# Feed-forward of a decoder block: rounding and clamping by conversion to int8, passes moved, maxima in halves, residual added on GpSimd

## What was changed

Tiles between the two ScalarE passes become int8, so the conversion rounds and clamps, and the clamps on VectorE and GpSimd are gone, with the constant. ScalarE now raises 2 chunks of h and VectorE 4. Block 0 goes through both passes before block 1 is raised. One silu of one column stands ahead of that, before any wait. The h3T loads are parted 1, 2 and 5 blocks, and those after the first are issued once the first has landed. The maximum is taken over 3 chunks at a time. GpSimd adds the residual.

```diff
@@ -4,6 +4,7 @@
 
 FP32 = mybir.dt.float32
 BF16 = mybir.dt.bfloat16
+INT8 = mybir.dt.int8
 INT32 = mybir.dt.int32
 ALU = mybir.AluOpType
 ACT = mybir.ActivationFunctionType
@@ -2167,13 +2168,13 @@
         top = sb("top", [P, 2, 4])
         top1 = sb("top1", [1, 2])
         row_scale = sb("row_scale", [P, D])
-        xc = [sb(f"xc{i}", [P, TB, FC, L]) for i in range(2)]
+        xc = [sb(f"xc{i}", [P, TB, FC, L], INT8) for i in range(2)]
         xq = [sb(f"xq{i}", [P, TB, FC, L], BF16) for i in range(2)]
         act_gate = [sb(f"act_gate{i}", [P, NT]) for i in range(RING)]
         h = sb("h", [P, IC, B * L])
-        h_top = sb("h_top", [P, NB])
-
-        hcs = keep["h3T"][:].rearrange("p b c t -> p (b c t)")
+        h_top = sb("h_top", [P, 2 * NB])
+
+        hcs = keep["h3T"][:].rearrange("p b c t -> p (b c t)").bitcast(INT8)
         hc = [hcs[:, i * IC * NT:(i + 1) * IC * NT].rearrange("p (c n) -> p c n", n=NT) for i in range(2)]
         hq = [sb(f"hq{i}", [P, IC, NT], BF16) for i in range(2)]
         x2 = [sb(f"x2_{i}", [P, TB, TT, D]) for i in range(2)]
@@ -2189,35 +2190,28 @@
         h_zero = sem("h_zero")
         max_turned, max_found, max_spread, scale_ready = sem("max_turned"), sem("max_found"), sem("max_spread"), sem("scale_ready")
         scale_step = sem("scale_step")
-        x_raised, x_clip, xq_ready = sem("x_raised"), sem("x_clip"), sem("xq_ready")
+        x_raised, xq_ready = sem("x_raised"), sem("xq_ready")
         gate_mm, up_mm, silu_ready, h_ready = sem("gate_mm"), sem("up_mm"), sem("silu_ready"), sem("h_ready")
         h_maxed = sem("h_maxed")
-        h_raised, h_part, h_clip, hq_ready = sem("h_raised"), sem("h_part"), sem("h_clip"), sem("hq_ready")
+        h_raised, h_part, hq_ready = sem("h_raised"), sem("h_part"), sem("hq_ready")
         rows_mm = sem("rows_mm")
         down_mm = sem("down_mm")
         y_scaled, y_ready = sem("y_scaled"), sem("y_ready")
         x2_loaded = [sem(f"x2_loaded{i}") for i in range(2)]
         out_stored = [sem(f"out_stored{i}") for i in range(2 * TB)]
         CHUNKS = [P] * (IC - 1) + [ILAST]
-        RAISED = 4
-        H3_PARTS = (range(0, 1), range(1, 4), range(4, NB))
-
-        LOW, HIGH = ROUND - QMAX - 1.0, ROUND + QMAX
-
-        def clamp_x(engine, queue, n):
-
-            queue.wait_ge(x_raised, n + 1)
-            if n == 1:
-                queue.wait_ge(xq_ready, 1)
-            apart(queue)
-            dst = xc[n % 2][:].rearrange("p b c t -> p (b c t)")
-            engine.tensor_scalar(dst, dst, LOW, HIGH, ALU.max, ALU.min).then_inc(x_clip, 1)
+        RAISED = 2
+        HALF = IC // 2
+        H3_PARTS = (range(0, 1), range(1, 3), range(3, NB))
 
         block = ctx.enter_context(nc.Block())
 
         @block.sync
         def _(sp):
             for i, blocks in enumerate(H3_PARTS):
+                if i == 1:
+
+                    sp.wait_ge(h3_loaded[0], 16)
                 for n in blocks:
                     sp.dma_start(keep["h3T"][:, n * TB:(n + 1) * TB],
                                  dram["h3T"][n * TB:(n + 1) * TB].rearrange("b p c t -> p b c t")).then_inc(h3_loaded[i], 16)
@@ -2262,7 +2256,6 @@
             for k in ("gate", "up"):
                 last = nc.vector.tensor_scalar(io_scale[k][:], w_scale[k][:], top[:, 0, 2:3], None, ALU.mult)
             last.then_inc(scale_ready, 1)
-            clamp_x(nc.vector, dve, 0)
             dve.wait_ge(scale_ready, 1)
             for n in range(NB):
                 for c in range(IC):
@@ -2271,22 +2264,22 @@
                     dve.wait_ge(up_mm, i + 1)
                     nc.vector.scalar_tensor_tensor(h[0:m, c, n * NT:(n + 1) * NT], ps_up[i % RING][0:m], io_scale["up"][0:m, c:c + 1],
                                                    act_gate[i % RING][0:m], ALU.mult, ALU.mult).then_inc(h_ready, 1)
-                dve.wait_ge(h_ready, IC * (n + 1))
-                if n == 0:
-                    dve.wait_ge(h_zero, 1)
-                nc.vector.tensor_reduce(h_top[:, n:n + 1], h[:, :, n * NT:(n + 1) * NT], AX.XY, ALU.max,
-                                        apply_absolute_value=True).then_inc(h_maxed, 1)
-            dve.wait_ge(h_maxed, NB)
+                    if (c + 1) % HALF == 0:
+                        half = slice(c + 1 - HALF, c + 1)
+                        dve.wait_ge(h_ready, i + 1)
+                        if i == IC - 1:
+                            dve.wait_ge(h_zero, 1)
+                        at = i // HALF
+                        nc.vector.tensor_reduce(h_top[:, at:at + 1], h[:, half, n * NT:(n + 1) * NT], AX.XY, ALU.max,
+                                                apply_absolute_value=True).then_inc(h_maxed, 1)
+            dve.wait_ge(h_maxed, 2 * NB)
             scale_of(1, h_top[:])
 
             def quantise_h(n):
                 if n >= 2:
                     dve.wait_ge(hq_ready, n - 1)
-                nc.vector.tensor_scalar(hc[n % 2][:, RAISED:], h[:, RAISED:, n * NT:(n + 1) * NT], top[:, 1, 3:4], ROUND,
-                                        ALU.mult, ALU.add).then_inc(h_part, 1)
-                dve.wait_ge(h_raised, n + 1)
-                dve.wait_ge(h_part, n + 1)
-                nc.vector.tensor_scalar(hc[n % 2], hc[n % 2], LOW, HIGH, ALU.max, ALU.min).then_inc(h_clip, 1)
+                nc.vector.tensor_scalar(hc[n % 2][:, RAISED:], h[:, RAISED:, n * NT:(n + 1) * NT], top[:, 1, 3:4], None,
+                                        ALU.mult).then_inc(h_part, 1)
 
             quantise_h(0)
             dve.wait_ge(rows_mm, 1)
@@ -2302,19 +2295,19 @@
 
                     if k >= 2 * TB:
                         dve.wait_ge(out_stored[k % (2 * TB)], 16 * (k // (2 * TB)))
-                    if j == 0:
-                        dve.wait_ge(x2_loaded[n % 2], 16 * (n // 2 + 1))
                     nc.vector.tensor_tensor(y[k % (2 * TB)][:], ps_down[k % (2 * RING)], row_scale[:].unsqueeze(1).broadcast_to([P, TT, D]),
                                             ALU.mult).then_inc(y_scaled, 1)
-                    dve.wait_ge(y_scaled, k + 1)
-                    nc.vector.tensor_tensor(y[k % (2 * TB)][:], y[k % (2 * TB)][:], x2[n % 2][:, j], ALU.add).then_inc(y_ready, 1)
 
         @block.gpsimd
         def _(pool):
             nc.gpsimd.memset(h[DH:P, IC - 1], 0.0).then_inc(h_zero, 1)
             pool.wait_ge(h_zero, 1)
-            for n in range(1, NB):
-                clamp_x(nc.gpsimd, pool, n)
+            for n in range(NB):
+                pool.wait_ge(x2_loaded[n % 2], 16 * (n // 2 + 1))
+                for j in range(TB):
+                    k = TB * n + j
+                    pool.wait_ge(y_scaled, k + 1)
+                    nc.gpsimd.tensor_tensor(y[k % (2 * TB)][:], y[k % (2 * TB)][:], x2[n % 2][:, j], ALU.add).then_inc(y_ready, 1)
 
         @block.scalar
         def _(act):
@@ -2327,31 +2320,33 @@
                         act.wait_ge(h3_loaded[i], 16 * len(part))
                 nc.scalar.activation(xc[n % 2][:].rearrange("p b c t -> p (b c t)"),
                                      keep["h3T"][:, n * TB:(n + 1) * TB].rearrange("p b c t -> p (b c t)"),
-                                     ACT.Copy, bias=ROUND, scale=top[:, 0, 3:4]).then_inc(x_raised, 1)
+                                     ACT.Copy, scale=top[:, 0, 3:4]).then_inc(x_raised, 1)
 
             def lower_x(n):
-                act.wait_ge(x_clip, n + 1)
+                act.wait_ge(x_raised, n + 1)
 
                 if n >= 2:
                     act.wait_ge(up_mm, IC * (n - 1))
                 nc.scalar.activation(xq[n % 2][:].rearrange("p b c t -> p (b c t)"), xc[n % 2][:].rearrange("p b c t -> p (b c t)"),
-                                     ACT.Copy, bias=-ROUND).then_inc(xq_ready, 1)
+                                     ACT.Copy).then_inc(xq_ready, 1)
 
             def raise_h(n):
                 if n >= 2:
                     act.wait_ge(hq_ready, n - 1)
-                nc.scalar.activation(hc[n % 2][:, 0:RAISED], h[:, 0:RAISED, n * NT:(n + 1) * NT], ACT.Copy, bias=ROUND,
+                nc.scalar.activation(hc[n % 2][:, 0:RAISED], h[:, 0:RAISED, n * NT:(n + 1) * NT], ACT.Copy,
                                      scale=top[:, 1, 3:4]).then_inc(h_raised, 1)
 
             def lower_h(n):
-                act.wait_ge(h_clip, n + 1)
+                act.wait_ge(h_raised, n + 1)
+                act.wait_ge(h_part, n + 1)
                 if n >= 2:
                     act.wait_ge(down_mm, TB * (n - 1))
-                nc.scalar.activation(hq[n % 2][:], hc[n % 2], ACT.Copy, bias=-ROUND).then_inc(hq_ready, 1)
-
+                nc.scalar.activation(hq[n % 2][:], hc[n % 2], ACT.Copy).then_inc(hq_ready, 1)
+
+            nc.scalar.activation(act_gate[0][:, 0:1], ident[:, 0:1], ACT.Silu)
             raise_x(0)
+            lower_x(0)
             raise_x(1)
-            lower_x(0)
             act.wait_ge(scale_ready, 1)
             for n in range(NB):
                 for c in range(IC):
```

(2 more changed lines are left out.)

## The program it belongs to

```python
QMAX = 127.0
def _act_fake_quant(x, clip_factor):
    scale = sigmoid(clip_factor) * max(abs(x)) / QMAX        # one maximum over the whole tensor
    return clip(round(x / scale), -QMAX - 1.0, QMAX) * scale
...
h3 = _layernorm(x)
g = _act_fake_quant(h3, clip_x)
h = silu(g @ wq_gate.T) * (g @ wq_up.T)                      # weights quantised by row
x = x + _act_fake_quant(h, clip_down) @ wq_down.T
```

## The kernel as it stood

| what | value |
|---|---|
| median of 3 runs | 1386.14 us (1386.09 to 1393.61) |
| the profiled execution | 1386.71 us, span 1384.8 us |
| busy over the span | PE 83%, DVE 72%, ACT 64%, POOL 49% |
| feed-forward starts (first DMA issue for h3T) | 1247.94 us |
| gate and up: first matmul, end of the last maximum | 1259.89 us, 1333.01 us |
| starts of three successive block maxima (DVE L2277) | 1278.36, 1286.61, 1295.65 us |
| DVE product of one chunk (L2272), mean | 744 ns |
| scale of h known, ScalarE starts on h | 1335.27 us |
| starts of two successive lower_h (ACT L2350) | 1348.50, 1353.18 us |
| starts of y multiplies one block apart (DVE L2307) | 1355.97, 1361.16 us |
| mean of raise_h on ScalarE (L2343, 128x2048), of raise on DVE (L2285, 128x1024), of y multiply (L2307) | 2002, 748, 683 ns |
| granted clock, 1340:1350 us, then 1350:1370 us | 0.71, 1.00 |

### Profiler output for the unedited kernel

One profiled execution on the slowest core, in us unless ns is written; L12 is line 12 of the kernel. 1 busy time (PEld: TensorE's weight loads), 2 busy tenths in 40 slices (PEclk: granted clock), 3 DMA queues, 4 the chain that ended last, 5 costly groups with the idle time before them and its releaser, 6 DMA issues. The chain is left out here.

```text
span 1384.8 us, 28620 instructions
## 1 busy us (share of the span) xinstructions
PE 1144.8 (83%) x9241; PEld 838.1 (61%) x9315; DVE 999.5 (72%) x2151; ACT 889.6 (64%) x1709; POOL 676.6 (49%) x2175
## 2 busy tenths in 40 slices
PE   3999999595677879999999999999999877865754
PEld 3776677395556656766766776676677644542223
DVE  4998989599355567667867777787787567524888
ACT  2687778521344558778878777887787665435666
POOL 2677776581325544465555456555544642114400
PEclk9899999855557789999999999999999998986979
DMA  2333432596322334233433434343332431104005
GB/s 68 131 137 130 166 132 115 169 220 163 120 75 85 92 106 133 87 121 104 128 102 105 138 102 129 104 132 115 108 120 85 125 101 49 52 32 159 0 17 197
DMA packets 141511, 154.18 MB, mean 111 GB/s; under 512 B 47771, under 2 KB 106291, under 8 KB 141363
## 3 DMA queue, kind: packets, MB, share of 16 engines
q1 hardware_dynamic: 141362, 152.35, 35.7%
HBM read 93.32 MB, written 58.72 MB: 110 GB/s over the span
## 5 line engine op out<-in xcount | busy, mean ns | idle before, releaser
L2088 DVE TENSOR_REDUCE x_maxima<-x_psA 128x2 f32<-128x512 f32 x248 | 170.8, 689 | 106.8 <-PE x_psA L1416 104.8
L1672 ACT ACTIVATE x_PT<-x_psB 128x512 f32<-128x512 f32 x240 | 143.0, 596 | 53.8 <-PE x_psB L1440 49.5
L1679 ACT ACTIVATE x_psA<-x_mask_q 128x512 f32<-128x512 bf16 x239 | 142.5, 596 | 49.2 <-DVE x_maxima L2088 46.3
L279 DVE SCALAR_TENSOR_TENSOR a_conv<-a_ps_proj,taps,a_conv 128x253 f32<-128x253 f32 (+2 forms) x288 | 115.5, 469 | 19.9 <-ACT a_conv L333 19.8
L1416 PE MATMUL x_psA<-x_Ks,x_Qs 96*128 96x256 bf16 x496 | 99.0, 282 | 17.6 <-ACT x_psA L1679 17.1
L502 PE MATMUL a_ps_proj<-a_hT,wqkv 128*128 128x256 f32 x384 | 103.1, 416 | 11.9 <-DVE a_conv L279 8.2
L1440 PE MATMUL x_psB<-x_Qs,x_Ks 98*128 98x256 bf16 x480 | 93.2, 275 | 8.0 <-issue 6.4
L502 PEld LDWEIGHTS a_ps_proj<-a_hT,wqkv 128*128 128x128 f32 x384 | 75.4, 207 | 26.4 <-issue 10.3
L1832 POOL TENSOR_SCALAR x_parts_q<-x_rest 128x512 bf16<-128x512 f32 x16 | 23.9, 1495 | 115.2 <-DVE x_rest L2064 115.2
L1437 PE MATMUL x_psB<-x_mask_k,x_ident_bf 128*128 128x512 bf16 x170 | 66.1, 389 | 13.3 <-ACT x_PT L1672 10.8
L1454 PE MATMUL x_psO<-x_PT,x_V 128*32 128x256 f32 x1024 | 70.9, 396 | 1.1 <-ACT x_PT L1672 1.0
(11 more groups left out here) (392 smaller groups left out, 3388.1 us busy)
## 6 DMA issues: line engine op xcount, KB each, us to landing
scratch_keypack<-a_keypack SPq DMA_DIRECT2D x16, 768.0 KB, 3.3
c_keypack<-scratch_keypack SPq DMA_DIRECT2D x16, 768.0 KB, 4.7
x_Ks<-scratch_k_parts SPq DMA_DIRECT2D x192, 64.0 KB, 2.2
b_matrix<-in_long_padded SPq DMA_DIRECT2D x16, 512.0 KB, 6.2
scratch_k_parts<-x_parts_k SPq DMA_DIRECT2D x32, 192.0 KB, 2.4
scratch_q_parts<-x_parts_q SPq DMA_DIRECT2D x32, 192.0 KB, 2.3
x_Qs<-scratch_q_parts SPq DMA_DIRECT2D x32, 192.0 KB, 2.8
a_x_in<-in_x SPq DMA_DIRECT2D x16, 256.0 KB, 2.7
```

Of the source, the lines that this page charges most:

```text
L279: nc.vector.scalar_tensor_tensor(acc, ps_proj[PROJ_BANK[p]][:, c, 0:L - j], taps[:, p, c, TAPS - 1 - j:TAPS - j], acc, ALU.mult, ALU.add). ...
L1672: nc.scalar.activation(PT[:, k % (2 * GROUP)], bank_B(b, k)[0], ACT.Exp, scale=XD ** -0.5).then_inc(pexp_ready, 1)
L1679: nc.scalar.activation(psA[:].rearrange("p t q -> p (t q)"), mask_q[:, k % 2].rearrange("p s k -> p (s k)"), ACT.Copy).then_inc(mask_writt ...
L2088: nc.vector.tensor_reduce(maxima[:, t, 2 * pair:2 * pair + 2], bank_A(b, k)[0], AX.X, ALU.max).then_inc(maxed, 1)
```

## On the chip

Change in run time: -1.5%.

The changed kernel takes 1370.3 us (median), the kernel before, run beside it, 1388.6 us. The medians lie 18.4 us apart; the measured ratio is 0.9848, 95% interval 0.9811 to 0.9884, which is 21 us less, with 16 to 26 us as the interval. The profiled executions have spans of 1384.8 and 1364.0 us, 20.8 us apart.

What follows compares the result with a forecast made beforehand. VectorE was taken to set the pace of gate and up, ScalarE then that of down. Gains of 4 + 6 + 1.7 + 9 + 1.7 - 1 = 21.4 us gave 1364.7; forecast 1364.5 us, 8 in 10 between 1359 and 1371.

Steps and rivals of the forecast that it cites:

- the first pass: Gate and up: half maxima let the rings bridge each, 7.8 us per block for 8.6; gain 6 us plus 1.7 after the last product.
- this mechanism: Gate and up: the long maximum of 3.35 us fills both rings, TensorE stops and its clock falls; a block takes 8.6 us.
- The start: Start of the feed-forward: silu 0 waits only for block 1's load, at about 1258 us instead of 1262.30; gain 4 us.
- a shorter queue: Start: block 1's load, issued later but in a shorter queue, lets silu 0 come at about 1258 us.
- The second pass: Down: seven steps gain about 1.3 us each, 9 us, first quantisation 1.7 more, last x2 load gives back about 1.
- the last x2 load gives back about 1 us: End of the second pass: the last x2 load takes about 1 us off the gain.
- pacemaker: Down: ScalarE bounds with lower 2.75 and raise 1.0, 3.8 us per block, in place of VectorE's 5.19 us.
- the adds: Down: GpSimd's two residual adds take 2.1 us per block.
- Int8 ran at the fp32 pace: Whole sum: it assumed that int8 operands run at the fp32 pace.
- The strongest way to a slower kernel: Lowering and VectorE's raise twice as long on int8: down block about 6.5 us, 10 us lost, about 1390 us in all.

## Afterwards

### Why the prediction was right, and where two of its steps missed

**The outcome.** The kernel was forecast at 1364.5 us, 21.4 us less by its sum, with 1359 to 1371 as the range; it took 1370.3, for 1388.6 before. The profiled feed-forward fell from 136.7 to 115.5 us, 21.2 us less. That the sum met this within 0.2 us is luck in part: the first pass (gate and up, with the maxima) gave 2.0 us more than forecast and the second (quantising h, down, the residual) 2.1 us less. The range held the time near its upper end. The kernel before, from whose 1386.1 us the sum was taken off, itself stood at 1388.6 when measured beside the change, and the time ahead of the feed-forward differs by microseconds from execution to execution.

**The main cause is the maximum taken in halves.** It gives 9 of the 21 us. With the whole maximum put back into the changed kernel, the first pass went from 61.0 to 70.0 us; with the half maxima put alone into the kernel before, it went from 70.7 to 61.8. A whole maximum holds VectorE for 3.35 us. The rings of three PSUM banks between TensorE and VectorE fill, and TensorE stands for 1.8 to 3.0 us. On about every other block its matmul pairs then come back at 1.06 us for 0.59, which is the level of 1.2 GHz for that of 2.4. A half takes 1.75 us, and TensorE's stops shrink to 0.8 to 1.0 us: the clock stays at 1.00, VectorE is busy 7.9 of 8 us, and a block takes 7.52 us for 8.61. The Trainium skill, "Perfetto Trace Analysis", section "Optimizing Scalar/DVE Operations", has this remedy for an engine that isn't saturated but causes bubbles on another: breaking up its instructions. The trace agrees. VectorE, though the busiest engine of the first pass, was busy only 6.4 to 7.5 of 8 us before, and breaking up paid although its maxima came to take 28.1 for 26.8 us.

**The first pass was under-estimated.** The prediction named this mechanism, but took 7.8 us per block and 7.7 us in all; it was 7.52 and 9.7. It left 0.4 us per block for waits that were nearly gone: six products about 0.69 apart and two maxima 1.67 apart make 7.5, and the block took 7.52.

**The start came out as forecast, and nearly all of it is order.** 4 us were forecast, 3.9 measured. With the old start put back into the changed kernel (block 1 raised ahead of block 0's lowering, the old parts of the loads, no early silu), the feed-forward took 3.1 us more. The prediction had the first silu wait only for block 1's load, coming through a shorter queue at about 1258 us. The silu did wait for that load alone, but the queue is not where the gain lies. From the raise of block 1 to the first silu it was 4.56 us and is 1.06, as lowering (1.06), first matmuls (about 1.2) and table load (1.28 us) no longer stand between them: 3.5 us. The other 0.4 us is block 1's load, raised 9.2 us into the feed-forward for 9.6; as with the old loads that time was 8.4, 9.0 and 9.6 us in three profiles, this is scatter and no gain of the new order of loads.

**The second pass was over-estimated: 7.6 us for 9.7.** The step that failed is that the last x2 load gives back about 1 us. ScalarE took over as pacemaker at 3.84 us per block, as forecast (3.8), and VectorE's last multiply came 9.8 us sooner within the pass. But GpSimd's adds waited 7.0 us for loads of x2, the input that is added to the result, each of which is issued only when the block two before it has been added; the last block also waited for a store of y. With a third x2 buffer the pass took 39.6 us for 42.0, so the loads alone took back 2.4 us, 1.4 more than forecast. The other 0.7 us of the shortfall was not isolated; the adds, forecast at 1.04 us each from an earlier stage, took 1.27 us at the median and up to 2.25, and waits for stores of y remain with the third buffer too.

**Int8 ran at the fp32 pace,** as the sum assumed; the 128x3072 lowering took 2750 ns from int8 and 2752 from fp32. The strongest way to a slower kernel, int8 operands at twice the time, did not occur.

**What each part was worth.** The halves gave 9.0 us, the order of the start 3.5, and ScalarE's raising two chunks of h in place of four 3.9 (with four again, the second pass took 45.9 us for 42.0). That is 16.4 of the 21.2 us. The other 4.8 us are what is left over and were not measured by a run of their own: 3.7 in the second pass, where VectorE's clamp went and the residual moved, 0.7 in the first pass, all ahead of its first maximum, and the 0.4 of load scatter. The residual's move to GpSimd has no part in them that shows: with the add back on VectorE the second pass took 41.7 us for 42.0.

### What to carry to other kernels

When a long reduction sits in the loop of the fullest engine, compare it with what the rings between the engines can bridge; here splitting it cost 1.3 us of VectorE's time in all, kept TensorE's clock at 1.00 and gave 9 us. When an engine is relieved, look at which engine sets the pace next before moving more off the first: here ScalarE's 3.84 us per block left the residual's move without a gain. A faster stage asks for its loads sooner, so count how many blocks ahead a load is issued: a third x2 buffer gave the second pass 2.4 us. When a sum comes out right, check it term by term: here misses of 2.0 and 2.1 us cancelled.

### What the runs showed of the hardware

- A store to int8, which here does the rounding and the clamping, had no price that the trace shows. ScalarE's 128x2048 raise took 2.00 us to fp32 before and to int8 with four chunks of h given back to it; VectorE's 128x1024 raise of the same two kernels took 0.75 us in the mean and at the median.
- VectorE's raise and GpSimd's add disturb each other at times. In the changed kernel seven of eight raises took 1.28 to 1.29 us and one 1978 ns; with the add back on VectorE and GpSimd idle, none took over 1287 ns. The add took 1261 ns at best and up to 2249. The Trainium skill, "SBUF — State Buffer", section "Who interferes with whom", says that GpSimd shares a pair of ports with VectorE's two-port modes, which tensor_scalar can enter; the instruction that is issued first has the pair to its end, and the other is blocked. The rows agree in direction; which instruction held which was not isolated here.
- GpSimd's two-operation clamp of 128x1024 fp32 took 3.62 us for VectorE's 0.69, and still cost nothing per block while it was hidden: with it and with half maxima, the first pass kept the changed kernel's 7.52 us per block.
